# The second step's gathers wait for the first step's selections

### What is the reference?

```python
e = jnp.stack([tbl_0[ids[:, 0]], ..., tbl_31[ids[:, 31]]], axis=1)   # (2048, 32 fields, 32)
h = e                                                                # two layers, then one of width 1
z = jnp.einsum('bhd,bmd,ohm->bod', h, x, W.reshape(O, H, F))
z = jax.nn.relu(z + b[None, :, None])
h, direct = (z[:, :half, :], z[:, half:, :])                         # the last layer: direct = z
z = jnp.sum(jnp.concatenate(directs, axis=1), axis=-1)
h = jnp.concatenate([z, dense_ctx], axis=1)
h = jnp.maximum(h @ W_top1 + b_top1, 0.0)
h = jnp.maximum(h @ W_top2 + b_top2, 0.0)
y = h @ W_top3
```

### What does the change do?

Ahead of its gathers of a step, POOL waits until six banks of selections are made. This wait stood before the third step's gathers (s == 2) and now stands before the second step's (s == 1). POOL runs in order, so it still comes before those of the third step.

```diff
                 if s >= 2:
 
                     pool.wait_ge(scratch_in[slot], 48 * (s // 2))
-                if s == 2:
+                if s == 1:
                     pool.wait_ge(selected, 2 * N_SELECT)
                 for g in range(G_ROWS):
                     at = s * G_ROWS + g
```

### What did one profiled run look like?

One profiled execution on the slowest core, in us unless ns is written; L12 is line 12 of the kernel. 1 busy time (PEld: TensorE's weight loads), 2 busy tenths in 40 slices (PEclk: granted clock), 3 DMA queues, 4 the chain that ended last, 5 costly groups with the idle time before them and its releaser, 6 DMA issues.

```text
span 331.5 us, 3406 instructions; the slowest of 8 cores (324.8 to 331.5 us)
## 1 busy us (share of the span) xinstructions
PE 307.6 (93%) x912; PEld 171.1 (52%) x912; DVE 271.6 (82%) x240; ACT 191.4 (58%) x692; POOL 112.9 (34%) x104
## 2 busy tenths in 40 slices
PE   1893994899999999999999999999999999999997
PEld 0361433456555555556555645564556555555574
DVE  1343457799999989998999899999999899988840
ACT  1120311235896569666867687748684778478532
POOL 3781580024832583148423852286100000000000
PEclk9998797999999999999999999999999999999997
DMA  6557799959946894479565975598369800500000
GB/s 169 155 119 150 167 188 196 217 149 209 210 108 163 174 232 119 129 158 206 114 173 136 200 140 160 129 196 154 109 152 204 169 15 22 169 0 0 3 0 0
DMA packets 18245, 45.26 MB, mean 137 GB/s; under 512 B 4001, under 2 KB 10034, under 8 KB 16178
## 3 DMA queue, kind: packets, MB, share of 16 engines
q1 hardware_dynamic: 12450, 29.68, 39.7%
q0 software_dynamic: 4400, 12.06, 17.5%
q10 hardware_dynamic: 1376, 3.30, 3.8%
HBM read 29.31 MB, written 3.15 MB: 98 GB/s over the span
## 4 chain that ended last, share of the span: by engine, by line
PE 78%; DMA 3%; DVE 2%; ACT 2%; issue 1%; SPq 0%; DVEq 0%; ACTq 0%
PE Z_even L740 29%; PE Z_odd L740 27%; PE Z L740 15%; DMA hs<-hs 3%; PE G L752 2%; PE Z_odd L793 2%; PE S L760 1%; DVE low L639 1%; ACT r L514 1%; PE Z L720 1%; PE Z L766 1%; PE Z_even L766 1%; DVE raw L631 1%; ACT high L466 1%; DVE plain L631 0%
## 5 line engine op out<-in xcount | busy, mean ns | idle before, releaser
L466 ACT ACTIVATE high<-raw 128x1024 fp32r<-128x1024 f32 (+1 forms) x64 | 63.6, 1001 | 89.9 <-DVE raw L631 89.6
L422 POOL DMA_INDIRECT gath<-table,rows_sb x64 | 93.7, 1463 | 17.3 <-issue 17.0
L631 DVE TENSOR_TENSOR plain<-xs,hs 128x1024 f32<-128x1024 f32 (+1 forms) x56 | 85.3, 1523 | 0.2
L631 DVE TENSOR_TENSOR raw<-xs,hs 128x1024 f32<-128x1024 f32 x56 | 67.5, 1218 | 6.2 <-DMA hs<-hs 6.0
L639 DVE TENSOR_TENSOR low<-raw,high 128x1024 fp32r<-128x1024 f32 x56 | 68.4, 1222 | 3.7 <-ACT high L466 3.6
L740 PE MATMUL Z_odd<-plain,w_sb 128*128 128x512 f32 x144 | 66.1, 595 | 0.0
L740 PE MATMUL Z_even<-plain,w_sb 128*128 128x512 f32 x144 | 65.9, 595 | 0.0
L740 PE MATMUL Z<-plain,w_sb 128*128 128x512 f32 x128 | 60.2, 614 | 6.0 <-DVE plain L631 6.0
L503 ACT ACTIVATE direct<-direct 128x32 f32<-128x32 f32 x224 | 47.6, 214 | 0.2
L631 DVE TENSOR_TENSOR plain<-xs,y 128x2048 f32<-128x2048 f32 (+1 forms) x18 | 36.8, 2049 | 9.8 <-DMA xs<-fields_scratch 6.4
L740 PEld LDWEIGHTS Z<-plain,w_sb 128*128 128x128 f32 x128 | 25.0, 197 | 32.9 <-issue 24.9
(11 more groups left out here) (75 smaller groups left out, 265.6 us busy)
## 6 DMA issues: line engine op xcount, KB each, us to landing
hs<-hs SPq DMA_DIRECT2D x24, 448.0 KB
xs<-fields_scratch SPq DMA_DIRECT2D x15, 512.0 KB, 10.6
xs<-fields_scratch POOLq DMA_DIRECT2D x14, 512.0 KB, 7.3
fields_scratch<-gath SPq DMA_DIRECT2D x24, 128.0 KB, 2.2
xf<-fields_scratch SPq DMA_DIRECT2D x8, 256.0 KB, 5.5
y<-fields_scratch SPq DMA_DIRECT2D x14, 128.0 KB, 2.7
y<-fields_scratch POOLq DMA_DIRECT2D x14, 128.0 KB, 3.6
xf<-fields_scratch POOLq DMA_DIRECT2D x7, 256.0 KB, 5.3
```

The costliest lines, as they stand in the source:

```text
L422: nc.gpsimd.indirect_dma_start(gath[:, slot, g * D:(g + 1) * D], None, table, bass.IndirectOffsetOnAxis(rows_sb[:, at:at + 1], 0)).then_in ...
L466: nc.scalar.activation(to, src, ACT.Copy).then_inc(high_done, 1)
L631: nc.vector.tensor_tensor(to, in0, in1, ALU.mult).then_inc(done[KIND[q]], 1)
```

### How fast was the old version?

| what | before |
|---|---|
| time, median of 3 | 332.14 us (331.9 to 355.75) |
| profiled execution, its own time | 333.29 us |
| its span, slowest core (324.8 to 331.5 over the cores) | 331.5 us |
| PE busy | 307.6 us (93%) |
| DVE busy | 271.6 us (82%) |
| ACT busy | 191.4 us (58%) |
| POOL busy | 112.9 us (34%) |
| 64 gathers on POOL, busy | 93.7 us, 1463 ns each |
| PE busy from 80 to 280 us | 200.0 of 200 us |
| PE busy from 23 to 32 us | 3.53 of 9 us |
| DMA engines' busy share, 23 to 32 us and 40 to 56 us | 0.88 and 1.03 |

### What did the forecast say?

The prediction took PE to bound most of the span, with the change acting in the start-up. A 0.3 us gain and a 1.1 us cost summed to +0.8 us, giving 332.9 us, range 330.6 to 336.5.

### What happened to the run time?

The kernel now needs 1.7% more time.

| what | before | after |
|---|---|---|
| time, median of 4 executions | 332.03 us | 337.94 us (336.75 to 338.14) |
| ratio to before | 1 | 1.0172 (95% interval 1.0141 to 1.0202) |
| profiled execution, its own time | 333.29 us | 336.75 us |
| its slowest core's span | 331.5 us | 335.0 us |
| spans over the 8 cores | 324.8 to 331.5 us | 326.6 to 335.0 us |

The change makes the kernel 5.9 us slower. The profiled execution of the changed kernel is the fastest of its four, so the two traces show 3.5 us of the 5.9.

A forecast was written before the change was run, and what follows sets the result against it.

The forecast's parts named there:

- Over most of the span PE is the bound, and the change acts in the start-up: Whole span: PE bounds most of it; the change acts only in the start-up, where PE and DVE wait for transfers.
- The last selection matmul ends at 22.21, so the first gather begins near 22.5: Second step's eight gathers on POOL: they wait for PE's last selection, so begin near 22.5 us instead of 15.45.
- 1.40 us from one gather to the next, and then the short landing of 1.5 us: Second step's gathers: last ends near 33.2 us, its store goes out near 34.7, 2.2 us later than before.
- The copies of hs start no later than before: Queue that copies hs: ready near 39.5 us, before hs is there at 40.10, so that start holds.
- Half of the 2.2 us of delay, 1.1 us, reaches PE: Second step's loads, sharing engines with hs copies: 1.1 us reaches PE through waits near 51.96 and the next layer's first products.
- 0.3 us gained at the wait for the first step's xs, which ended at 30.55: First step's store and loads: fewer gathers share the DMA engines at first, taking 0.3 us off DVE's wait for xs.
- the prediction's own good case: Start-up: first store and loads finish over 1 us sooner without the gathers, the later delay is absorbed; 331.0 us.
- The bad end is gathers of 2 us each and copies of hs 3 to 4 us late, 337 to 339 us: Start-up: gathers take about 2 us each beside the xs loads, hs copies start 3 to 4 us late; 337 to 339 us.

### Why was the prediction wrong?

The prediction was 332.9 us, with a range of 330.6 to 336.5, and the kernel took 337.94 us, which is 5.9 us slower than before. The measured main cause is that the second step's gathers start too late, on the slowest core at 25.44 us. Its fields therefore reach HBM too late, with the store at 38.60 instead of 32.52. Two things follow on that core: the DMA engines, full from 40 to 64 us (0.97 busy), stand nearly idle from 32 to 40 (0.13 busy instead of 0.56), and the SP queue, which issues in order, sends the copies of hs only at 42.40, 3.0 us after hs is there. How the cost divides between these two is not shown.

Gates in the kernel before that have no event of PE in them show the cause. With the gathers held back to about 26 us by small additions on POOL alone, and PE's selections at the full clock, a core had the store at 38.92 and a span of 334.8 us, against 335.0 us of the changed kernel's slowest core. With POOL held until a later load of the first step (`xq`) had landed, the gathers began at 27.5 to 30.6 us and the kernel took 343.4 us (ratio 1.0344).

The rows of the changed kernel's profiled execution, for its slowest core (core 0) and for one that began its gathers early (core 4), each with the window that gives the granted clock (third number from the end):

```profile
16.81 3.75 PE L817 MATMUL Z_odd<-gath,direct 128*128 128x256 f32 x8 [3.92 <-DMA gath<-table,rows_sb]
16.00:23.00 7.00, 6.19 (x15) 5.03 (x16) 0.69 (x1) 1.19 (x2) 0.00 (x0) 0.52 0.41 115
...
15.73 1.97 PE L817 MATMUL Z_odd<-gath,direct 128*128 128x256 f32 x8 [0.38 <-DMA gath<-table,rows_sb]
16.00:23.00 7.00, 6.52 (x28) 4.86 (x27) 3.88 (x5) 2.39 (x4) 1.27 (x2) 1.00 0.56 145
21.43 0.94 POOL L422 DMA_INDIRECT gath<-table,rows_sb  x1 [7.22 <-PE S L817]
```

Point by point:

- **Over most of the span PE is the bound, and the change acts in the start-up**: right. The stretch from 120 to 280 us is 100% PE in the changed kernel too.
- **The last selection matmul ends at 22.21, so the first gather begins near 22.5**: this step failed. It read the end of the selections off one core. The gate makes every core's gathers hang on its own PE, and the slowest core of eight sets the time. On the slowest core PE had stood 3.92 us before the selections, and its granted clock was 0.52 from 16 to 23 us, close to the lower level of 1.2 GHz. The 24 selection matmuls ended at 25.2, and the gathers began at 25.44. Another core of the same execution stood only 0.38 us, was granted 1.00 (2.4 GHz) and began its gathers at 21.43. The Trainium skill, "TensorE: Matmul & The Clock Gate", Part 1, says that the throttled state is the default and that activity releases it; the trace agrees, with 0.52 and 1.00 on these two cores. Before the change a fallen clock did not reach the second step: the three cores with 0.76 in this stretch had spans of 325.7 to 329.6 us, where the slowest core, with 1.00, had 331.5. After it, it also delayed the second step.
- **1.40 us from one gather to the next, and then the short landing of 1.5 us**: the landing was right (last gather ended at 37.09, store at 38.60). The spacing was 1.53 us, which adds 0.9 us. Together with the start (2.9 us) this is why the store came at 38.60 and not at 34.7: the delay against before was 6.1 us, where 2.2 was forecast.
- **The copies of hs start no later than before**: it held on seven of eight cores. On the slowest the SP queue was still behind its store and loads, and the copies went out at 42.40, although hs was complete at 39.4. Over all the profiled kernels the copies went out with hs on 70 of the 71 cores whose store was out by 35.9 us, and 3.6 to 4.1 us behind the store on the 17 with a store at 37.8 or later.
- **Half of the 2.2 us of delay, 1.1 us, reaches PE**: this term failed too. Between the two slowest cores 6.1 us of delay gave 3.5 us of span, which looks like the forecast share, but these are cores of two executions. Within the changed kernel's one execution, core 0 had its store 5.5 us later than core 4 (38.60 and 33.09) and a span 6.3 us longer (335.0 and 328.7). Over the kernels in which POOL was held back in other ways, the median core lost 1.4 us for each microsecond that the gathers started beyond about 23 us. The path was also named narrowly, as the wait for the copies of hs. With POOL's loads held back until the first copy had landed, that wait disappeared, and the next one, for the loads, grew to 8.44 us on the slowest core, at 336.75 us in all; but that edit also made the loads and the third step's gathers some 7 us later. The Trainium skill, "DMA: Bandwidth & Descriptors", section on queues, rings and completion order, says that each DMA engine goes round between the queue rows that have work for it. The trace is in line with that: the wait for the copies, 3.5 to 8.4 us on the eight cores, was gone as soon as the other queue's loads were held back.
- **0.3 us gained at the wait for the first step's xs, which ended at 30.55**: too small, and again read off one core. On the slowest core that wait ended at 30.61. But over the eight cores it had ended at 30.55 to 33.69 before (median 32.7) and now ended at 29.94 to 31.75 (median 30.6), so the typical gain was 2 us. This is what the prediction's own good case assumed (loads over 1 us sooner). The later delay was still not absorbed.
- **The bad end is gathers of 2 us each and copies of hs 3 to 4 us late, 337 to 339 us**: the size was right, and the copies on the slowest core were in fact 2.3 us later than before (42.40 against 40.10), but for another reason. Only one of the gathers took 1.91 us; they were late by their start. The range ended at 336.5, short of this case, because the lateness had been priced from a single core.

The size of the effect isn't the same each time. The first measurement gave 1.0172 (1.0141 to 1.0202); the same kernel measured again later gave 1.0056 (0.9984 to 1.0128), 335.5 us, which lies inside the predicted range. A difference in how many cores begin the selections at a fallen clock fits, since the gathers began at up to 25.4 us in one profiled execution and at up to 22.0 in the other, but this wasn't shown. In that second one the slowest core (335.1 us) began its gathers at 21.39 us and lost time only later, when DVE stood 4.55 us until 96.54 and PE 2.75 us until 100.02. Why it did stays open, so lateness of the gathers doesn't explain every slow core.

### What carries over to other kernels?

When a step is moved, ask which later transfers stand behind it, in the DMA engines and in the order of the queue that issues them, even if every engine seems to be waiting for something else. Here the DMA share just ahead of the full stretch was the sign (0.13 instead of 0.56), and so was the queue that sent the copies of hs 3.0 us after hs was ready. A wait that ties one engine's prefetch to another engine's compute takes over that engine's worst core and its clock, so price it from all cores and not from the one that the page shows.

### What did the runs show of the hardware?

- Lateness has a knee in this kernel. With POOL held only until the first store had landed, the gathers started some 5 us later than before and the time didn't change measurably (ratio 1.0009, though the median core was 1.0 us longer). Beyond about 23 us each microsecond cost the median core 1.4 us. In the changed kernel the granted clock of the slowest core was 0.86 from 40 to 64 us, where it was 0.93 before, with PE busy 16.20 us of the 24 instead of 18.04. How much of the excess over one to one this makes was not measured.
- Twenty-four matmuls of 128x256 took 5.4 us at a granted clock of 1.00 and 8.4 us where it was 0.52 for most of them.
- Small additions on GpSimd that wait for each other took 0.34 us each in a row of four (1.37 us), 0.48 us in a row of fifteen (7.13 us), and from 0.35 to 0.61 us in a row of seven, by the core (2.47 to 4.28 us), beside the first step's loads.
